# A decoder layer on one core: first norms made in the last two rounds of attention, setup's last DMAs in another order, and fewer TensorE products in the tail

**Trace summary.** How to read it: one execution, slowest core, us unless ns; L and a number is a source line. 1 busy time by engine, 2 the same in 40 slices (tenths; PEclk the granted TensorE clock), 3 DMA queues, 4 the chain that set the end, 5 groups by cost and what they waited for, 6 DMA issues and landing times. The chain is left out here.

```text
span 3153.7 us, 76876 instructions
## 1 busy us (share of the span) xinstructions
PE 2971.6 (94%) x28584; PEld 2468.2 (78%) x28584; DVE 2664.7 (84%) x6077; ACT 1859.9 (59%) x5938; POOL 646.4 (20%) x929
## 2 busy tenths in 40 slices
PE   5799999999999999999999999999999999549999
PEld 3688888888888888888888888888888888436665
DVE  3688889888888989898989898989888898689984
ACT  3466666666666666666666666666656666433332
POOL 2121112121212121121212121212111211063220
PEclk8899999999999999999999999999989999759999
DMA  5433333333323333323233323333323332120000
GB/s 197 148 107 94 107 91 106 89 108 95 96 81 108 95 108 93 108 90 109 85 108 95 100 80 92 102 95 108 94 94 95 108 95 62 39 73 24 21 14 17
DMA packets 401686, 286.19 MB, mean 91 GB/s; under 512 B 231714, under 2 KB 362914, under 8 KB 383652
## 3 DMA queue, kind: packets, MB, share of 16 engines
q1 hardware_dynamic: 401316, 281.27, 29.3%
HBM read 230.48 MB, written 50.73 MB: 89 GB/s over the span
## 5 line engine op out<-in xcount | busy, mean ns | idle before, releaser
L1020 DVE SCALAR_TENSOR_TENSOR conv<-xb,convw,conv 128x512 f32<-128x512 f32 x768 | 592.1, 774 | 102.2 <-ACT conv L739 87.3
L536 PE MATMUL bank<-x_hi,w_hi 128*128 128x512 f32 x1024 | 428.4, 418 | 16.0 <-PEq L266 13.7
L536 PE MATMUL bank<-x_hi,w_lo 128*128 128x512 f32 x1024 | 401.9, 392 | 0.0
L536 PE MATMUL bank<-x_lo,w_hi 128*128 128x512 f32 x1024 | 400.2, 391 | 0.0
L733 ACT ACTIVATE xb<-bank 128x512 f32<-128x512 f32 x256 | 161.3, 630 | 309.4 <-PE bank L536 283.2
L548 PE MATMUL bank<-w_hi,x_hi 128*128 128x256 f32 x1024 | 303.7, 297 | 1.8 <-ACT conv L739 1.8
L548 PE MATMUL bank<-w_lo,x_hi 128*128 128x256 f32 x1024 | 290.2, 283 | 0.0
L548 PE MATMUL bank<-w_hi,x_lo 128*128 128x256 f32 x1024 | 289.9, 283 | 0.0
L1085 POOL TENSOR_TENSOR small<-small,half 128x4 f32<-128x4 f32 x64 | 64.5, 1007 | 1062.3 <-DVE small L851 1062.3
L1113 POOL COPY halo<-xb 128x12 f32<-128x12 f32 x256 | 93.0, 363 | 861.5 <-ACT xb L733 861.4
L536 PEld LDWEIGHTS bank<-x_hi,w_hi 128*128 128x128 f32 x1024 | 193.3, 189 | 53.1 <-issue 16.6
(11 more groups left out here) (246 smaller groups left out, 7595.4 us busy)
## 6 DMA issues: line engine op xcount, KB each, us to landing
x_hi<-x_hi_scratch SPq DMA_DIRECT2D x63, 1024.0 KB, 4.9
x_lo<-x_lo_scratch SPq DMA_DIRECT2D x63, 1024.0 KB, 7.6
E<-decay_scratch SPq DMA_DIRECT2D x64, 512.0 KB, 5.6
M_scratch<-M SPq DMA_DIRECT2D x128, 256.0 KB, 2.3
w_raw<-in_w_proj SPq DMA_DIRECT2D x64, 384.0 KB, 8.3
w_raw<-in_w_out SPq DMA_DIRECT2D x32, 256.0 KB, 7.3
Tc<-T_scratch SPq DMA_DIRECT2D x64, 128.0 KB, 2.4
xT<-in_x_chunks SPq DMA_DIRECT2D x1, 4096.0 KB, 12.5
```

Source lines behind the costliest of these rows:

```text
L536: mm = pe.matmul(banks[j % 2][:].rearrange("p (b t) -> p b t", b=B), lhsT=t[f"w_{p}"][:, k, j, :], rhs=t[f"x_{q}"][:, k], start=i == 0, st ...
L1020: dve.scalar_tensor_tensor(out=y3, in0=xb[:, :, i:i + C], scalar=t["convw"][:, j, i:i + 1], in1=y3, op0=ALU.mult, op1=ALU.add).then_inc(on ...
```

**Timings so far.**

- median of 3 runs: 3155.28 us (3153.14 to 3159.15)
- profiled execution, its own time: 3155.52 us
- its span: 3153.7 us, 76876 instructions
- PE, DVE, ACT, POOL busy: 94%, 84%, 59%, 20% of the span

**Task.**

```python
x = layernorm(x + attn(x))
x = layernorm(x + wkv(k=x, v=ctx))
x = layernorm(x + ffn(x))

def attn(h):                        # 32 value heads, 16 key heads, 128 wide
    q, k, v = split(silu(causal_conv4(h @ w_qkv)));  z = h @ w_z
    beta = sigmoid(h @ w_b);  g = -exp(A_log) * softplus(h @ w_a + dt_bias)
    # per token: S = S * exp(g);  S += k (v - k S)^T beta;  o = q S
    og = o * silu(z)
    return (og * rsqrt(mean(og * og) + 1e-6) * norm_w) @ w_out

def wkv(w, u, k, v):                # a scan over tokens, each channel alone
    # y = (A p + e^(u+k) v) / (A q + e^(u+k)), p and q decayed by w

def ffn(x):                         # 64 blocks of rank 16, the top 4 by norm of A x
    v = einsum(routes, A x);  return x @ W.T + bias + einsum(routes, B, v)
```

**Change tried.** Five things are edited.

1. In `setup`, SP issues the zeros for `T` right behind the weights, and no longer saves `ends`; those four saves are now `attention`'s first DMAs (r = -3). The wait for them stands in front of the load of `ends` in r = -2, and `acc` is loaded in r = -2 in place of r = -1. ACT splits all six parts of the first weights in one go.
2. The twelve tiles of `acc` of chunks 0 to 2 get their first norm in attention: chunk 0 and chunk 1 in round 62, chunk 2 in round 63, each as one group of four tiles (`norm1(c)` on DVE, POOL and ACT).
3. The tail norms only the four tiles of chunk 3, one ahead of the loop and one in each of the rounds -6 to -4.
4. `by_time` begins with one product of 512 columns, and the four transposes are plain products with the identity, added on top.
5. The bias is one product of two rows. Its operand is made by three DVE operations behind the first clip.

```diff
             load(t["w_raw"][:, k], a["w_proj"][0, :, k], "d_w")
+        sp.wait_ge(on["zeroed"], 8)
+        sp.dma_start(scratch["T"][0:8 * 128 * Q].rearrange("(p n) -> p n", p=128), t["U0"][:, 0:2, :].rearrange("p u s -> p (u s)")).then_inc(on["d_scratch"], 16)
         save(0)
...
-        sp.wait_ge(on["ends"], 1)
-        for b in range(B):
-            sp.dma_start(scratch["ends"].rearrange("h (c b) -> h c b", b=B)[:, :, b], t["ends"][of_batch(b)],
-                         allow_slow_non_contiguous=True).then_inc(on["d_scratch"], 16)
-        sp.wait_ge(on["zeroed"], 4)
-        sp.dma_start(scratch["T"][0:8 * 128 * Q].rearrange("(p n) -> p n", p=128), t["U0"][:, 0:2, :].rearrange("p u s -> p (u s)")).then_inc(on["d_scratch"], 16)
         sp.wait_ge(on["d_in"], 32)
-        sp.wait_ge(on["d_scratch"], 16 * (2 * B + 1) + 32 * NC)
+        sp.wait_ge(on["d_scratch"], 16 * (B + 1) + 32 * NC)
     def gpsimd(pool):
...
         for r in range(-3, NS):
             s, p, n = r + 1, r + 2, r + 3
-            if r == -1:
-                sp.dma_start(t["acc"][:], a["x"].rearrange("b (c p) d -> p b c d", p=128)).then_inc(on["d_acc"], 16)
+            if r == -3:
+                for b in range(B):
+                    sp.dma_start(scratch["ends"].rearrange("h (c b) -> h c b", b=B)[:, :, b], t["ends"][b * HV:(b + 1) * HV],
+                                 allow_slow_non_contiguous=True).then_inc(on["d_ends_out"], 16)
             if 0 <= s < NS and s % NC == 0:
                 fetch_wout(s // NC)
             if 0 <= p < NS and p % NC == 0:
...
                     sp.wait_ge(on["S_first"], 2 * ((p - 2) // NC + 1))
                     if scaled(p - 1):
                         sp.wait_ge(on["S_next"], 2 * scaled(p - 1))
+                if p == 0:
+                    sp.dma_start(t["acc"][:], a["x"].rearrange("b (c p) d -> p b c d", p=128)).then_inc(on["d_acc"], 16)
+                    sp.wait_ge(on["d_ends_out"], 16 * B)
                 sp.dma_start(two("ends", p)[:], ends_rows[p % NC, p // NC].partition_broadcast(128)).then_inc(on["d_ends"], 16)
             if 0 < n < NS:
...
             act.activation(t["wout_hi"][:, j], wout_raw[:, j], ACT.Copy).then_inc(on["wout_hi"], 1)
+        def norm1(c):
+            act.wait_ge(on["ln_rstd"], 2 * c + 2)
+            for b in range(B):
+                st, row = t["ln"][:, c, b], t["acc"][:, b, c]
+                act.activation(row, row, ACT.Identity, bias=st[:, 11:12], scale=st[:, 9:10]).then_inc(on["ln_x"], 1)
         def project(s, j):
             bank = banks[j % 2]
...
             if state:
                 lengths(r)
+            if r == NS - 2:
+                norm1(0)
...
             if state:
                 turn(r)
+            if r == NS - 1:
+                norm1(1)
+                norm1(2)
...
             dve.scalar_tensor_tensor(out=lo_j, in0=banks[6 + j][:], scalar=t["normw"][:], in1=hi_j.bitcast(F32), op0=ALU.mult,
                                      op1=ALU.subtract).then_inc(on["onT_lo"], 1)
+        def norm1(c):
+            st = t["ln"][:, c]
+            for b in range(B):
+                dve.bn_stats(st[:, b, 2:8], t["acc"][:, b, c]).then_inc(on["ln_stats"], 1)
+            for b in range(B):
+                dve.wait_ge(on["ln_stats"], 10 * c + b + 1)
+                dve.bn_aggr(st[:, b, 0:2], st[:, b, 2:8]).then_inc(on["ln_stats"], 1)
+            dve.wait_ge(on["ln_stats"], 10 * c + 8)
+            dve.tensor_scalar(st[:, :, 8], st[:, :, 1], EPS_LN, None, ALU.add).then_inc(on["ln_stats"], 1)
+            dve.tensor_scalar(st[:, :, 10], st[:, :, 0], -1.0, None, ALU.mult).then_inc(on["ln_stats"], 1)
         for r in range(-2, NS):
             state, solve, ahead = r >= 0, 0 <= r + 1 < NS, 0 <= r + 2 < NS
...
                 gram(r + 1)
             if ahead:
                 taps(r + 2, 0)
+            if r == NS - 2:
+                norm1(0)
             if solve:
                 base(r + 1)
+            if r == NS - 2:
+                norm1(1)
             if state:
                 output(r)
                 update(r)
             early = TAPS - 1 if r % NC in (0, NC - 1) else 1
             if ahead:
                 taps(r + 2, 1, range(early))
+            if r == NS - 1:
+                norm1(2)
             if state:
                 factors(r)
...
+        def norm1(c):
+            st = t["ln"][:, c]
+            pool.wait_ge(on["ln_stats"], 10 * c + 10)
+            pool.tensor_tensor(st[:, :, 9], st[:, :, 8], t["mhalf"][:], ALU.pow).then_inc(on["ln_rstd"], 1)
+            pool.wait_ge(on["ln_rstd"], 2 * c + 1)
+            pool.tensor_tensor(st[:, :, 11], st[:, :, 9], st[:, :, 10], ALU.mult).then_inc(on["ln_rstd"], 1)
...
                 after(r + 2, 2)
                 after(r + 2, 3)
+            if r == NS - 2:
+                norm1(0)
+            if r == NS - 1:
+                norm1(1)
+                norm1(2)
             if state:
                 factors(r)
             if fresh:
...
     def tensor(pe):
         def by_time(i):
-            pe.wait_ge(on["xn1"], i // KT * NC + NC)
+            pe.wait_ge(on["xn1"], i // KT + 1)
             pe.wait_ge(on["nw"], 2)
             pe.wait_ge(on["tpos"], 1)
             if i:
                 pe.wait_ge(on["E2"], i)
+            pe.matmul(banks[0][:], lhsT=t["nw_row"][:, part(i % KT)], rhs=t["tpos"][:], start=True, stop=True)
             for c in range(NC):
-                pe.transpose(banks[0][:, part(c)], t["acc"][:, i // KT, c, part(i % KT)], eye)
-                mm = pe.matmul(banks[0][:, part(c)], lhsT=t["nw_row"][:, part(i % KT)], rhs=t["tpos"][:, part(c)], start=False,
+                mm = pe.matmul(banks[0][:, part(c)], lhsT=t["acc"][:, i // KT, c, part(i % KT)], rhs=eye, start=False,
                                stop=True, skip_group_check=True)
             mm.then_inc(on["kk"], 1)
...
                 mm.then_inc(on["arrows"], 1)
         def base(i):
-            pe.wait_ge(on["bias_lo"], 1)
+            pe.wait_ge(on["bias_lo"], 3)
             if i >= 2:
                 pe.wait_ge(on["yn"], i - 1)
             for n, (k, p, q) in enumerate(TERMS):
                 pe.matmul(joined(i)[:], lhsT=two(f"x2{p}", i)[:, k, :], rhs=t[f"W_{q}"][:, k, :], start=n == 0, stop=False)
-            for q in ("hi", "lo"):
-                mm = pe.matmul(joined(i)[:], lhsT=t["ones_r"][:], rhs=t[f"bias_{q}"][:], start=False, stop=False)
+            mm = pe.matmul(joined(i)[:], lhsT=t["ones_r"][:], rhs=t["bias_2"][:], start=False, stop=False)
             mm.then_inc(on["base"], 1)
         def turn_z(i, h):
...
             dve.memset(t["ones"][:], 1.0).then_inc(on["ones"], 1)
             dve.wait_ge(on["ones"], 1)
-            dve.tensor_tensor_scan(t["tpos"][:], t["ones"][:], t["ones"][:], 0.0, ALU.mult, ALU.add).then_inc(on["tpos"], 1)
+            dve.tensor_tensor_scan(t["tpos"][:], t["ones"][0:1], t["ones"][0:1], 0.0, ALU.mult, ALU.add).then_inc(on["tpos"], 1)
             dve.tensor_copy(t["ones_r"][:], t["ones"][:, 0:128])
+        def bias():
+            lo = t["bias_row"]
             dve.wait_ge(on["bias_hi"], 1)
-            dve.tensor_tensor(t["bias_lo"][:], t["bias_row"][:], t["bias_hi"][:].bitcast(F32), ALU.subtract).then_inc(on["bias_lo"], 1)
+            dve.tensor_tensor(lo[:], lo[:], t["bias_hi"][:].bitcast(F32), ALU.subtract).then_inc(on["bias_lo"], 1)
+            dve.wait_ge(on["bias_lo"], 1)
+            dve.tensor_scalar(lo[:], lo[:], eye[0:2, 1:2], None, ALU.mult).then_inc(on["bias_lo"], 1)
+            dve.wait_ge(on["bias_lo"], 2)
+            dve.scalar_tensor_tensor(out=t["bias_2"][:], in0=t["bias_hi"][:].bitcast(F32), scalar=eye[0:2, 0:1], in1=lo[:], op0=ALU.mult,
+                                     op1=ALU.add).then_inc(on["bias_lo"], 1)
         def clip(i):
             k = i % KT
...
-        dve.wait_ge(on["fills"], 6)
         norm1(0)
-        norm1(1)
+        dve.wait_ge(on["fills"], 5)
         columns()
-        for i in range(2, LN1_AHEAD):
-            norm1(i)
         clip(0)
+        bias()
         for r in range(-6, NT):
             if r >= 1:
                 norm3(r - 1)
```

More of the change, by code:

```diff
@@ L1302, in scalar, with norm1 @@
     def scalar(act):
-        def norm1(i):
-            st = two("st", i)
-            act.wait_ge(on["rstd1"], 2 * i + 2)
-            act.activation(tokens(i), tokens(i), ACT.Identity, bias=st[:, 11:12], scale=st[:, 9:10]).then_inc(on["xn1"], 1)
+        def norm1(b):
+            st, row = two("st", b), t["acc"][:, b, NC - 1]
+            act.wait_ge(on["rstd1"], 2 * b + 2)
+            act.activation(row, row, ACT.Identity, bias=st[:, 11:12], scale=st[:, 9:10]).then_inc(on["xn1"], 1)
         def split(k):
@@ L1358, in scalar @@
         act.activation(t["bias_hi"][:], t["bias_row"][:], ACT.Copy).then_inc(on["bias_hi"], 1)
-        for i in range(LN1_AHEAD):
-            norm1(i)
+        norm1(0)
         act.wait_ge(on["cols"], 4)
@@ L1586, in gpsimd @@
```

(5 more changed lines are left out.)

78 lines of the change are left out of this document (38 added, 40 removed).

**After the run.**

| | before | after |
|---|---|---|
| median | 3154.21 us (4 runs, 3150.74 to 3159.15) | 3111.63 us (4 runs, 3107.52 to 3114.6) |
| profiled execution, its span | 3153.7 us | 3112.8 us |
| PE, DVE busy | 94%, 84% | 95%, 86% |

What follows compares the result with a forecast made beforehand. PE bounds attention's long middle; in the tail PE and DVE stand close, so both must lose work. Terms of -12.6 + 6.0 - 24.6 = -31.2 us against 3155.52 gave 3124.3, forecast 3125, range 3111 to 3139.

Steps and rivals of the forecast that it cites:

- Steps 1 and 2: End of setup and attention's start: attention starts 7.2 us earlier, 6.2 us lost again behind the moved `ends` saves.
- step 2: Attention's start: `convw` waits behind the moved `ends` saves; PE stalls 4.2 us plus 2 at low clock, +6.2 us.
- Step 3: Attention's first rounds: `acc` issued a round earlier ends the long waits for N and Tc, -11.6 us.
- Step 4: Rounds 62 and 63: first norms of twelve tiles mostly add to the chain, +6.0 us, bounds 3.5 and 9.
- Step 5: Start of the tail: the first clip comes 5.4 us earlier, net -5.3 us.
- Steps 6 and 7: Tail rounds: fewer PE products (PE's round 20.0 to 18.9) and fewer first norms on DVE, together -19.3 us.
- The middle: Attention's rounds before round 62: the change puts nothing into them, 0 us.
- A: First rounds give less: the reload of x meets `acc` and comes late; 3132 us, or 3135; chance 0.2.
- B: Small costs are smaller: `convw` lands at its lower bound, a group of norms hides; 3117 us, chance 0.15.
- C: Tail: DVE and PE alternate in waiting, rounds keep 19.9 us; 3134 us, chance 0.06.
- D: Tail: PE waits in each of rounds 0 to 8, which take about 24.1 us; slower, 3169 us, chance 0.03.

Runs made afterwards that it cites:

- e7: The changed kernel with `convw` issued ahead of the four `ends` saves: 3118.33 us, the changed kernel on the same chip 3117.46.
- e10: The changed kernel with `convw` ahead of the `ends` saves and `acc` loaded in four quarters, one a round: 3110.51 us, ratio 0.9862.
- e6: e2 with the `acc` load back at r = -1, ahead of the first M save: 3146.07 us, ratio 0.9976.
- e2: The kernel before with e1's addresses, T saved early, `ends` saved at attention's start, `acc` a round earlier, ACT's split in one go: 3134.99 us, ratio 0.9951.
- e8: The changed kernel with the second group of first norms behind x_part of the last solve, the third behind round 63's factors: 3111.53 us, ratio 0.9867.
- e3: The kernel before with only the first norms of twelve tiles moved into the last two rounds: 3143.78 us, ratio 0.9986.
- e4: The kernel before with only PE's products in the tail changed (exponent and bias): 3142.22 us, ratio 0.9977.
- e1: The kernel before with only tile addresses shifted (two unused tiles, `ends` in attention's scope): 3149.78 us against 3149.9, ratio 1.0004.

**Why the prediction was right or wrong.**

**Steps 1 and 2** came out 3 to 5 us better than forecast. The start is 8.1 us earlier instead of 7.2: SP reached x_lo's save 0.7 us sooner, and the barrier took the forecast's 0.5. In step 2 I took the upper bound: stall 4.2 and clock 2. Measured: stall 2.34 us, and 4 us in all up to the reload of x. The term was mis-sized in the landing of the `ends` saves: they land in 3.8 us, not in 7.3; I had taken that time from a queue that held 2 MB of x ahead of them. By this `convw` was through 9.5 us after the start, between my bounds of 8.3 and 10.8.
The Trainium skill's rule (DMA: Bandwidth & Descriptors, Queues, rings and completion order), that an increment lands only behind every earlier write of its DMA engine, fits what the runs show: `convw` took 6.1 us behind the four small saves, 1.8 in e7 and 4.2 in e10, where it went ahead of them. No run here tells an increment held back from data that itself waited behind the saves.

**Step 3** was right: M in 3.7 us, the wait for Tc gone, -10.6 by e6 and e2 for -11.6.

**Step 4** was right in its place (e8 takes it away again) and in its size only for the trace that answered first: +5.3, but +12 in two others. PE's idle time grew by 5.3 us on average, near the term's 6.0; what the term put at nothing is when PE's clock comes back, 1 to 8 us more than before.

**Step 5** held: -5.0 for -5.3, the clip 8.6 us into the tail.

**Steps 6 and 7** were right in the mechanism (e3 and e4) and 2.5 us too large: -16.8 for -19.3. From clip to clip rounds -3 to -1 lost 2.6, gained 1.6 and lost 1.1 us, 2.1 in all, where I had 4.8: part of the wait ahead of the clip moved a round on. The round behind them took 19.6 us before and after, where I had -1.2.

**The middle** is the step that failed. I wrote that the change puts nothing into attention before round 62 and gave these 61 rounds 0 us; between the two traces they differ by 10.8. The sentence holds: the instructions are the same, their addresses give none of it (e1), and over all traces neither the earlier start nor the changed kernel has a shorter middle (2493.5 to 2510.6 us in the four with the old start, 2499.1 to 2513.5 in the three of the changed kernel). What failed is the step from there to 0 us: the same instructions don't take the same time in each execution. The sum was made against one execution that had lost 10.2 us there to the clock, 8.6 of it in one round, with PE idle for 43.1 us; the result's own trace had lost 3.4, with 36.0 idle. The other three pieces together fell 1.2 us short of the sum, so the middle is the whole surplus of the traces.

A forecast from means of several traces would have been -15.7 for the start, 0, +4.4 and -16.7: -28 us, 5 short of the mean gain of 33. What the other 5 us are, the traces don't show. That the first result, 3111.63, still lies at the bottom edge of the range of 3111 to 3139 is luck: no term of the sum led there. The mean of all 17 executions of the changed kernel, 3119.2, lies within the forecast's own bounds of 3118 to 3130.

**The rivals.** A's mechanism exists (e7) but `acc` was through in time. B was right in half: the stall was smaller, but the second and third group of norms did not hide. C and D fell: rounds 2 to 8 took 19.1 or 19.2 us at a clock of 1.00.

**What to carry to other kernels.**

A time that one profile gives for unchanged work is a draw: look at its losses to the clock and its idle time, in more than one execution, before a change is measured against it. Where two engines stand within 3% of each other, count a saving only as far as the second one follows. A DMA pulled ahead has to be through before the next urgent one, and a group of instructions goes where its engine waits, not where its input is ready.
